# Two-layer language-model tower: embedding norms, small state-space products and first-expert logits put in another order

### Which function is being tuned?

```python
# embedding: three taps of a table, summed
out = sum_k where(valid, table_k[ids shifted by k - 1], 0)
# recurrent block; rms(t) = t / (norm(t) + 1e-6) * sqrt(128) * g, on a layer-normed input
xn = rms(x)
l1 = xn @ W1 + b1
l2 = xn @ W2 + b2
l1 = pointwise(conv9(l1))                 # along the sequence
r = sigmoid(l1 @ Wr + br); i = sigmoid(l1 @ Wi + bi)
log_a = -8 * softplus(lam) * r
a = exp(log_a); b = sqrt(1 - exp(2 * log_a)) * (i * l1)
h[t] = a[t] * h[t-1] + b[t]
x1 = h * gelu(l2) + skip
out = (gelu(m) * m) @ Wm2 + bm2 + x1      # m = rms(x1) @ Wm1 + bm1
# mixture of 8 experts, on the layer-normed x; all experts are computed
logits = xf @ Wg
topv, topi = top_k(logits, 2); gate_w = softmax(topv)
y = relu(xf @ W1[e] + b1[e]) @ W2[e] + b2[e]
y = (y - mean(y)) / sqrt(var(y) + 1e-5) * gamma[e] + beta[e]
out = sum over the two chosen experts of gate_w * y
# state-space block: needs powers of A, products C A^n ..., all from weights alone
```

### What does the change do?

- `norms_a` forms the scale with two operations ahead of the normalising where it had five; the square root of P times the variance becomes that of the variance, and the reciprocal of `std` is taken once for all groups afterwards.
- The order of embedding groups on VectorE becomes embed 0, norm 0, embed 1, norm 1, embed 2, embed 3, norm 2, norm 3; ScalarE takes the roots between the copies of the small products and the copies of the transposed groups.
- The products `q 8`, `q 12`, `fir`, `ext` and `ext2` move from the front list to behind the last gates' products; VectorE copies the first three of them out, ScalarE the last two. Products that convolution weights need (`taps`) keep their number and come a little earlier.
- VectorE centres the experts before it takes the convolution's quarter 1, multiplies by the gate of a quarter apart from the recurrence (`gate_lx`), and splits the bias `b2` in two parts with two quarters between them.
- The final normalising before the mixture has two groups ahead of the last `take_out0`; the transposes and logits of the four groups stand amid the experts' products of group 0, and the top-two search is done group by group. The exponential of the gate comes after all eight `hidden0(0, e)` on ScalarE.

```diff
...
         ssm_keys = [("pow", 0), ("q", 0), ("pow", 1), ("q", 1), ("pow", 2), ("q", 2), ("pow", 3), ("q", 4), ("pow", 4),
-                    ("q", 8), ("pow", 5), ("q", 12), ("pow", 6), ("w_b",), ("pow", 7), ("pow", 8), ("pow", 9),
-                    ("fir",), ("ext",), ("ext2",)]
+                    ("pow", 5), ("pow", 6), ("pow", 7), ("pow", 8), ("pow", 9), ("w_b",)]
+        tail_keys = [("q", 8), ("q", 12), ("fir",)]
+        last_keys = [("ext",), ("ext2",)]
         q_width = {0: 1, 1: 1, 2: 2, 4: 4, 8: 4, 12: 4}
-        mv_keys = [(w, n) for n in range(3) for w in ("l1", "taps")] + [("l1", 3)] + [("lx", c) for c in G]
+        mv_keys = [("l1", 0), ("taps", 0), ("l1", 1), ("taps", 1), ("taps", 2), ("l1", 2), ("l1", 3)]
+        mv_keys += [("lx", c) for c in G]
         mv_keys += [("wm1", g, m) for g in G for m in range(MULT)]
...
         mq = BankQueue(nc, ctx, "for_dve", bank[4:6], mv_keys)
-        tm_keys = [("woC",)] + ssm_keys
+        tm_keys = [("woC",)] + ssm_keys + tail_keys + last_keys
         tm_keys += [("pT", g) for g in G] + [("out0", g) for g in G] + [("logit0", g) for g in G]
...
                 if first == V_A:
-                    nc.scalar.activation(nrm[:, s], mv[:, s, 1], ACT.Sqrt, scale=float(P))
+                    nc.scalar.activation(nrm[:, s], mv[:, s, 1], ACT.Sqrt)
                 nc.scalar.activation(std[:, s], mv[:, s, 1], ACT.Sqrt, bias=eps_ln).then_inc(std_ready, 1)
...
-            def ssm_copies(lo, hi):
-                for key in ssm_keys[lo:hi]:
+            def ssm_copies(keys):
+                for key in keys:
                     if key[0] == "pow":
...
                         copy_out(tm, key, w_b, NS, P)
-                    elif key[0] == "fir":
-                        copy_out(tm, key, fir, P, GC)
                     elif key[0] == "ext":
...
             copy_out(tm, ("woC",), woC[:], NS, P)
-            ssm_copies(0, 6)
+            ssm_copies(ssm_keys[0:6])
             act.wait_ge(ld_const, 32)
...
             nc.scalar.activation(lamv[:, 3:4], lamv[:, 2:3], ACT.Ln).then_inc(lam_act, 1)
-            ssm_copies(6, 14)
+            ssm_copies(ssm_keys[6:11])
             root(V_A, 0)
-            ssm_copies(14, len(ssm_keys))
-            for g in range(NG - 1):
+            ssm_copies(ssm_keys[11:])
+            take_xT("xT_a", 0, scale=column("g"))
+            root(V_A, 1)
+            take_l1(0)
+            take_taps(0)
+            take_xT("xT_a", 1, scale=column("g"))
+            root(V_A, 2)
+            take_l1(1)
+            take_taps(1)
+            root(V_A, 3)
+            take_taps(2)
+            for g in range(2, NG):
                 take_xT("xT_a", g, scale=column("g"))
-                root(V_A, g + 1)
                 take_l1(g)
-                take_taps(g)
-            take_xT("xT_a", NG - 1, scale=column("g"))
-            take_l1(NG - 1)
...
                 nc.scalar.activation(rb[:, s], rb[:, s], ACT.Sqrt, scale=-1.0, bias=1.0).then_inc(decay_ready, 1)
+            ssm_copies(last_keys)
...
-            for g in G:
-                root(V_C, g)
-            for g in G:
-                take_xT("xT_c", g)
             def hidden0(g, e):
...
-            for e in range(E0 // 4):
+            root(V_C, 0)
+            root(V_C, 1)
+            root(V_C, 2)
+            take_xT("xT_c", 0)
+            take_xT("xT_c", 1)
+            root(V_C, 3)
+            hidden0(0, 0)
+            hidden0(0, 1)
+            take_xT("xT_c", 2)
+            hidden0(0, 2)
+            hidden0(0, 3)
+            take_xT("xT_c", 3)
+            for e in range(4, E0):
                 hidden0(0, e)
...
             nc.scalar.activation(sm[:, 1, :], sm[:, 0, :], ACT.Exp).then_inc(exp0_act, 1)
-            for e in range(E0 // 4, E0):
-                hidden0(0, e)
             for i in I:
...
                 dve.wait_ge(std_ready, V_A + g + 1)
-                link(nc.vector.reciprocal(rstd[:, s], std[:, s]))
-                link(nc.vector.tensor_tensor(qs[:, s], nrm[:, s], rstd[:, s], ALU.mult))
-                link(nc.vector.tensor_scalar(qs[:, s], qs[:, s], RMS_EPS, None, ALU.add))
+                link(nc.vector.scalar_tensor_tensor(out=qs[:, s], in0=std[:, s], scalar=RMS_EPS / SQD, in1=nrm[:, s],
+                                                    op0=ALU.mult, op1=ALU.add))
                 link(nc.vector.reciprocal(qs[:, s], qs[:, s]))
-                link(nc.vector.scalar_tensor_tensor(out=qs[:, s], in0=qs[:, s], scalar=SQD, in1=rstd[:, s],
-                                                    op0=ALU.mult, op1=ALU.mult))
                 normalise(h, xn, V_A, g, scale=qs)
...
-            for g in G:
-                embed(g)
-                norms_a(g)
+            embed(0)
+            norms_a(0)
+            embed(1)
+            norms_a(1)
+            embed(2)
+            embed(3)
+            norms_a(2)
+            norms_a(3)
+            mark(nc.vector.reciprocal(rstd[:], std[:]))
             dve.wait_ge(ld_numbers, 32)
...
-            def split_b2():
+            def split_b2_high():
...
                 link(nc.vector.tensor_tensor(b2_left, b, b2_hi, ALU.subtract))
+            def split_b2_low():
                 link(nc.vector.tensor_copy(b2_mid, b2_left))
...
-            def recur(c):
+            def gate_lx(c):
...
                 link(nc.vector.tensor_tensor(ig[:, s], ig[:, s], lx[:, s], ALU.mult))
+            def recur(c):
+                s = slice(c * GC, (c + 1) * GC)
                 dve.wait_ge(decay_ready, 3 * (c + 1))
...
             normalise(h, skip, V_A, 1, scale=rstd, signal=skip_ready)
-            take_lx(0)
             normalise(h, skip, V_A, 2, scale=rstd, signal=skip_ready)
             normalise(h, skip, V_A, 3, scale=rstd, signal=skip_ready)
+            take_lx(0)
+            centre_experts()
             take_lx(1)
-            centre_experts()
+            gate_lx(0)
             recur(0)
-            split_b2()
+            split_b2_high()
             take_lx(2)
+            gate_lx(1)
             recur(1)
+            split_b2_low()
             take_lx(3)
+            gate_lx(2)
             recur(2)
+            gate_lx(3)
+            for n in (8, 12):
+                copy_out(tm, ("q", n), area_q[0:NS, n * P:(n + GT) * P], NS, GC)
+            copy_out(tm, ("fir",), fir)
             recur(3)
...
             product(1)
+            tm.taken(dve, ("ext2",))
             add_x1(0)
...
                     take_out0(g - 1)
+            normalise(h, xn, V_C, 0)
+            normalise(h, xn, V_C, 1)
             take_out0(NG - 1)
-            for g in G:
-                normalise(h, xn, V_C, g)
+            normalise(h, xn, V_C, 2)
+            normalise(h, xn, V_C, 3)
...
                 nc.vector.tensor_copy(lg0[:, g * GT:(g + 1) * GT, :], src).then_inc(tm.emptied, 1)
-            tm.taken(dve, ("logit0", NG - 1))
-            for i in I:
-                mark(nc.vector.max(top[:, i, :], lg0[:, i, :]))
-            settle()
-            for i in I:
-                mark(nc.vector.max_index(topi[:, i, :], top[:, i, :], lg0[:, i, :]))
+                tm.taken(dve, ("logit0", g))
+                for i in range(g * GT, (g + 1) * GT):
+                    mark(nc.vector.max(top[:, i, :], lg0[:, i, :]))
+                settle()
+                for i in range(g * GT, (g + 1) * GT):
+                    mark(nc.vector.max_index(topi[:, i, :], top[:, i, :], lg0[:, i, :]))
             nc.vector.tensor_tensor(sm[:, 0, :], top[:, :, 1], top[:, :, 0], ALU.subtract).then_inc(exp0_ready, 1)
...
-            def ssm_products():
-                tm.taken(pe, ("woC",))
-                for at, key in enumerate(ssm_keys):
+            def ssm_products(keys):
+                for key in keys:
                     name, i = key if len(key) == 2 else (key[0], 0)
...
                             tm.taken(pe, {1: ("q", 0), 2: ("q", 1), 4: ("q", 2), 8: ("q", 4), 12: ("q", 4)}[i])
+                        if i in (2, 4, 8):
+                            tm.taken(pe, ("pow", {2: 0, 4: 1, 8: 2}[i]))
                         src = woC[:] if i == 0 else area_q[0:NS, (i - n if i < 8 else i - 8) * P:(i if i < 8 else i - 4) * P]
...
                     elif name == "ext":
-                        tm.taken(pe, ("pow", POW_LEVELS - 1))
+                        tm.taken(pe, ("fir",))
                         dst = tm.fill(pe, key)
...
-            ssm_products()
+            tm.taken(pe, ("woC",))
+            ssm_products(ssm_keys)
             pe.wait_ge(ld_const, 32)
...
                 mm(mq.fill(pe, ("l1", g)), w_attn[:, 0, :], xT[:, g * GC:(g + 1) * GC]).then_inc(mq.filled, 1)
-                if g < NG - 1:
-                    taps(g)
+                if g == 0:
+                    taps(0)
+                if g == 1:
+                    taps(1)
+                    taps(2)
             branch(0)
...
-            tm.taken(pe, ("ext2",))
+            ssm_products(tail_keys)
```

(25 more changed lines are left out.)

### What did one profiled run look like?

How to read it: one execution, slowest core, us unless ns; L and a number is a source line. 1 busy time by engine, 2 the same in 40 slices (tenths; PEclk the granted TensorE clock), 3 DMA queues, 4 the chain that set the end, 5 groups by cost and what they waited for, 6 DMA issues and landing times.

```text
span 595.6 us, 10294 instructions
## 1 busy us (share of the span) xinstructions
PE 484.5 (81%) x2944; PEld 372.3 (63%) x2944; DVE 331.1 (56%) x1123; ACT 283.7 (48%) x896; POOL 186.4 (31%) x192
## 2 busy tenths in 40 slices
PE   5769975589689889735999397999899999999940
PEld 2444421357646657634657164668899999999940
DVE  2473693956442797999078928001355555555526
ACT  3353658554146586742113852331365655566520
POOL 6503300000000000000300001777567777777750
PEclk9998998599788898976997887998799999999985
DMA  6550000000000000086000010222111222211128
GB/s 207 149 177 0 1 1 0 1 0 1 2 1 1 0 2 0 2 353 282 1 1 2 20 61 11 60 61 59 43 46 55 58 58 53 59 52 56 55 72 321
DMA packets 11712, 35.43 MB, mean 59 GB/s; under 512 B 4721, under 2 KB 5451, under 8 KB 11147
## 3 DMA queue, kind: packets, MB, share of 16 engines
q1 hardware_dynamic: 5451, 20.23, 8.9%
q0 software_dynamic: 6208, 14.55, 8.7%
HBM read 27.36 MB, written 7.41 MB: 58 GB/s over the span
## 4 chain that ended last, share of the span: by engine, by line
PE 63%; DVE 18%; ACT 8%; issue 5%; DMA 2%; POOL 1%; SPq 1%; DVEq 0%; POOLq 0%
PE pst L1248 48%; PE pst L1590 5%; DVE sb_x_row L778 2%; PE pst L1419 2%; ACT sb_sq L643 2%; PE pst L1473 2%; DVE sb_bn L764 2%; DVE sb_early L1015 2%; ACT sb_lpad L711 2%; DMA sb_late<-ys 1%; DVE sb_h L1036 1%; ACT sb_work L633 1%; PE pst L1607 1%; POOL ys L484 1%; PE pst L1255 1%
## 5 line engine op out<-in xcount | busy, mean ns | idle before, releaser
L741 ACT ACTIVATE sb_sq<-pst,sb_b1T 128x128 f32<-128x128 f32 x316 | 90.2, 368 | 71.1 <-PE pst L1248 71.1
L1248 PE MATMUL pst<-sb_xT,sb_zc 128*128 128x128 f32 x632 | 85.7, 280 | 1.9 <-DVE sb_xT L1219 1.9
L1248 PE MATMUL pst<-sb_work,sb_sq 128*128 x632 | 84.5, 277 | 0.6 <-DVE sb_x_row L1223 0.6
L475 POOL DMA_INDIRECT sb_area<-rows,sb_row_list x56 | 54.1, 966 | 97.2 <-DVE sb_row_list L1185 80.4
L1248 PEld LDWEIGHTS pst<-sb_xT,sb_zc 128*128 128x128 f32 x632 | 78.7, 196 | 2.4 <-issue 2.3
L1248 PE MATMUL pst<-sb_xT,sb_w_e 128*128 128x512 f32 x128 | 67.9, 662 | 13.5 <-ACT sb_late L701 10.6
L1248 PEld LDWEIGHTS pst<-sb_work,sb_sq 128*128 128x128 f32 x632 | 77.8, 194 | 0.8 <-issue 0.8
L463 POOL TENSOR_TENSOR sb_h<-sb_h,sb_row 128x512 f32<-128x512 f32 x4 | 4.9, 1264 | 215.1 <-DVE sb_x_row L778 215.1
L484 POOL DMA_INDIRECT ys<-sb_area,sb_dest_list x56 | 54.6, 976 | 23.4 <-issue 11.9
L1217 DVE COPY sb_zc<-sb_early 128x512 f32 x79 | 35.4, 448 | 35.0 <-issue 31.1
L1248 PEld LDWEIGHTS pst<-sb_xT,sb_w_e 128*128 128x128 f32 x128 | 24.0, 209 | 42.3 <-ACT sb_late L701 21.4
(11 more groups left out here) (279 smaller groups left out, 849.8 us busy)
## 6 DMA issues: line engine op xcount, KB each, us to landing
sb_work<-in_ffn_w SPq DMA_DIRECT2D x1, 4096.0 KB, 14.5
sb_early<-in_ffn_w SPq DMA_DIRECT2D x1, 4096.0 KB, 12.3
sb_late<-ys SPq DMA_DIRECT2D x4, 512.0 KB, 6.5
sb_row<-in_rows SPq DMA_DIRECT2D x1, 1216.0 KB, 8.3
rows<-sb_x_row SPq DMA_DIRECT2D x1, 1152.0 KB, 6.1
sb_w_e<-in_moe_w SPq DMA_DIRECT2D x2, 512.0 KB
sb_w_e<-in_ffn_w SPq DMA_DIRECT2D x2, 512.0 KB, 4.1
sb_xT<-ys SPq DMA_DIRECT2D x2, 512.0 KB, 7.8
```

The costliest lines, as they stand in the source:

```text
L475: pool.indirect_dma_start(out=xin(n), out_offset=None, in_=rows_dram[0:T, :], in_offset=bass.IndirectOffsetOnAxis(ap=row_list[:, n:n + 1], ...
L741: ins = nc.scalar.activation(hT[:, n % 2, f, :], bank[4 + n % 2][:, f * P:(f + 1) * P], ACT.Gelu, bias=b1T[:, bass.ds(e * FC + f, 1)])
L1248: return nc.tensor.matmul(out_, lhsT, rhs, start=start, stop=stop)
```

### What were the times without the change?

| | before |
|---|---|
| median of 3 runs | 602.38 us (600.87 to 602.69) |
| profiled execution | 597.82 us, span 595.6 us |
| granted TensorE clock, mean | 0.894 of full speed |
| busy: TensorE, VectorE, ScalarE, GpSimd | 81%, 56%, 48%, 31% |
| chain that ended last | PE 63%, DVE 18%, ACT 8%, issue 5% |

### What was expected?

TensorE was taken to bound the kernel over the span, but to wait for others in the three changed stretches. The terms summed as 602.4 - 10 - 4 + 0.5 - 6 = 582.9 us; forecast 583 us, range 577 to 591.

### Did it help?

The edit saved 4.5% of the run time.

The changed kernel took 572.33 us (median of 5 runs, 571.36 to 576.81), the kernel before 602.38 us beside it. By these two medians it is 30.0 us less. The ratio taken from all executions is 0.9549, with a 95% interval of 0.9512 to 0.9587, which is 27 us less, 25 to 29 by the interval. It is faster than my range, whose lower end was 577 us. The profiled execution of after took 576.81 us, the slowest of its five, with a span of 575.0 us, 20.6 us under the 595.6 us of before.

A forecast was written before the change was run, and what follows sets the result against it.

The forecast's parts named there:

- the gate's weights are needed only later: Mixture: the gate's weights come later but are needed only behind the first tiles; no cost was counted.
- The embedding: Last embedding group: VectorE starts it at about 28.3 us, its first matmul comes at 36.2 instead of 46.8; 10 us gain.
- The convolution: TensorE's 4.21 us wait for VectorE splitting the bias goes once the split has two parts; 4 us gain.
- The moved products: They fall into the some 8 us wait for the last gates and could hold the transposes by 0.5 us.
- The mixture: Interleaving 3.31 us of TensorE idle and 6.83 us of logits with the experts' products overlaps the two; 6 us gain.
- The way to the slower side: Denser start lowers the later clock, 19 us, plus some 3 us of engine waits: 605 us; chance of slower 0.03.

The follow-up runs named there:

- the front part of the change: New embedding-group order, roots in place, shorter scale, `q 8` to `ext2` behind the last gates, all else as the kernel before: 591.09 us, ratio 0.985.

### Why the direction was right and the time fell below the range

**The main cause.** The kernel became faster because TensorE, which carries most of the chain that ended last, stands idle less and runs part of its work at a higher clock. All of the gain lies ahead of the transposes of the gate's weights; what follows, some 412 us, did not change beyond its spread. In the profiled executions TensorE's idle time fell by 16.0 us (595.6 - 484.6 to 575.0 - 479.9) and its busy time by 4.6 us. From the means of the traces with and without each part, the first matmul of the last embedding group comes 8.8 us earlier (46.55 to 37.75 us). The stretch from there to the last gates' products, called the convolution below, is 7.1 us shorter (50.5 to 43.4). The stretch from the end of the feed-forward to the transposes of the gate's weights is 8.4 us shorter (12.5 less up to the first expert output, 4.1 given back). The sum is 24.3 us, and the whole change, timed a second time, took 24.3 us off (598.9 to 574.6 us; ratio 0.9593, 0.9542 to 0.9644). That the two agree to a tenth is chance: the two traces of the kernel before and the two of the whole change are 22.3 us apart in the mean of their spans. The first timing gave 30.0 us by its medians and 27 by its ratio (0.9549, 0.9512 to 0.9587). The intervals of the two ratios overlap.

**The steps that failed.** The forecast gave the lower clock no price: it took 4 us for the convolution's wait alone, where 7.1 were measured. In the mixture it took 6 us from lengths at the lower clock, where 12.5 were gained up to the first output. It also held that the gate's weights are needed only later, where 4.1 us were lost to them. With all terms as measured, the sum would still lie inside the forecast range, if only by 1 us; what carried the time below the range is told under "The level".

**The embedding: right in kind, 10 us forecast, 8.8 measured.** In this stretch TensorE does not wait much less (its idle time went from 16.1 to 15.3 us). The start of the last group on VectorE sets the end of the stretch, and part of the small products left it: TensorE was busy for 30.7 us in it before and for 22.7 after. I had VectorE start the last group at 28.3 us as soon as its rows had landed; it started at 28.01. But I carried the 6.85 us from there to the first matmul over from before with 1 us added for one more norm, and it took 9.97. The last two groups now come close together. TensorE and ScalarE take one behind the other, and the product of group 2 (2.08 us at a granted clock of 0.50) and ScalarE's 1.12 us for it stand ahead of group 3. With only the front part of the change that matmul came at 37.63 us, the same. The term was 1.2 us too large.

**The convolution: this term was mis-sized, 4 us forecast, 7.1 measured.** I counted the wait of 4.21 us, in which VectorE split the bias ahead of the third quarter, and saw that the matmuls behind it ran slowly, but gave that no price. From the end of the wait to the last gates' products the kernels with the wait took 9.75 to 11.03 us, those without it 7.87. With only the old order on VectorE put back into the changed kernel (experts centred behind quarter 1, gate products inside the recurrence, bias split in one piece) the median rose by 5.8 us, to 580.4 us. The wait of 4.22 us was back, the sixteen matmuls between it and the last gates' products took 10.88 us instead of 7.87, and the granted clock over them was 0.74 instead of 1.00. The 7.1 us are a mean over all traces with and without the wait; the two of the kernel before against the two of the changed kernel give 5.4 us. Which of the three edits on VectorE removes how much of the wait was not told apart. The Trainium skill says in "TensorE: Matmul & The Clock Gate", section "Part 1: The HAM clock gate", that the default state is throttled and activity releases it; here the traces agree, as only the kernels whose TensorE had just stood still for 4.2 us show slow matmuls at this place.

**The moved products: forecast 0.5 us of cost, measured none.** From the last gates to the first transposes it took 10.56 us where TensorE stood idle for 8.6 of them, and 10.45 to 10.52 us with the five products `q 8` to `ext2` in that gap.

**The mixture: 6 us forecast, 8.4 measured, from two errors.** The gain up to the first expert output was 12.5 us (26.0 to 13.6). I named an idle time of 3.31 us and 6.83 us of logits that could overlap with the experts' first products, and took 6 us from them. These are lengths of before, where the stretch of 26 us ran at a granted clock of 0.74; with transposes and logits amid the experts' products it ran at 1.00. Each row has the stretch, its length, the busy time (and instructions) of TensorE, of its weight load, of VectorE, ScalarE and GpSimd, and then TensorE's granted clock; first before:

```profile
150.50:176.50 26.00, 19.68 (x65) 12.57 (x64) 13.27 (x91) 9.32 (x15) 0.00 (x0) 0.74 0.01 1
```

then after:

```profile
136.00:149.50 13.50, 12.63 (x64) 7.89 (x62) 9.52 (x75) 7.92 (x14) 0.00 (x0) 1.00 0.01 2
```

Busy time alone fell by 7.05 us, from 19.68 to 12.63 us, for nearly the same instructions, and idle time by 5.45 us, from 6.32 to 0.87. In the kernel before the lower clock outlasted the pauses. The granted clock was 1.00 over the idle time ahead of the transposes and 0.70 over the transposes. Over the logits it was 0.50, though TensorE had no idle time there:

```profile
158.46:165.14 6.68, 6.68 (x33) 6.68 (x33) 0.57 (x3) 0.59 (x1) 0.00 (x0) 0.50 0.02 4
```

It stayed at 0.50 until 169.0 us, in the experts' first products, and was 1.00 from 171.8 us on. The new order takes away both the idle time and the closed block of logits; which of the two brought the clock up was not told apart.

Against this gain stands a step that failed outright: I wrote that the gate's weights are needed only behind the first tiles. TensorE needs them there, but VectorE takes the first expert outputs behind them in its own list. The last logits now end 2.7 us ahead of the first output instead of 11.2, and behind them come the top-two search, the exponential and the weights. So the first output is taken 3.9 us behind its start instead of 1.3, and up to the transposes of the weights 4.1 us are lost. With only the mixture's new order in the kernel of before that stretch took 12.4 us against 8.3. That the exponential stands behind all eight first products explains at most 1.2 us of it: VectorE gave its input at 148.25 us, and ScalarE was free at 149.4. A table load of 1.28 us follows in ScalarE's list. The Trainium skill, "ScalarE: Activation LUTs", section "What ACT_TABLE_LOAD costs", gives about 1283 ns for the load itself, and the trace agrees. The section's drain of about 1380 ns on top does not show here, as the load began 0.02 us behind the instruction before it and the exponential 0.01 us behind the load. That another order on VectorE would win the 4.1 us back was not tried.

**The level.** My sum took 19.5 us off; the stretches give 24.3. From 602.38 us that would be 578.1 us, just inside the range of 577 to 591, and 5.8 us above the measured 572.3. Of these, 3.5 us are in the kernel before, whose median was 602.4 us in the first timing and 598.9 in the second, and 2.3 in the changed kernel, 572.3 and 574.6 us. Four of the five executions of the changed kernel in the first timing took 571.4 to 574.0 us at a mean clock of 0.901 to 0.904, while the second timing gave 573.3 to 575.7 at 0.89 to 0.899. The kernel before spread from 596.2 to 602.4 us beside the experiments, with clocks of 0.880 to 0.897. So the last 5.8 us are of the size of the spread from one timing to another, and no stretch of a trace shows a gain there. The four fast executions were not profiled: why both medians fell on the side that widens the gap stays open, and the miss of the range hangs on that as much as on the terms.

**The way to the slower side** did not happen: I had feared 19 us from a lower clock where TensorE carries most of the chain and 3 us of new waits. The mean clock of the changed kernel (0.890 to 0.904) is not below that of the kernel before (0.880 to 0.897), and the long stretch behind the changed parts took 410.8 and 414.4 us before, 413.1 and 412.2 after.

### What carries over to other kernels?

Price a wait of a TensorE that bounds the kernel with the slow matmuls behind it, not by its bracket alone: here 4.2 us of wait came with 1.9 to 3.2 us more. Read the granted clock of a stretch before pricing its rows: a stretch at 0.74 is worth more than its idle time when another order lets it run at 1.00, here 7.05 us of busy time beside 5.45 us of idle time. When a result is moved behind other work, follow the list of the engine that consumes it, and ask what else stands behind it there.

### What I had not expected of the hardware

The same instructions behind the same wait do not take the same time from one execution to the next. The six matmuls of 512 columns at the head of the convolution took 4.35 us in one trace of the kernel before and 2.84 in the other, and 5.49 in three of the variants, with nothing changed in them; the four behind the wait of 4.21 us took 2.69 and 3.78 us in the two traces of before. The section of the Trainium skill named above ("TensorE: Matmul & The Clock Gate", "Part 1: The HAM clock gate") says that the number of slow matmuls is run-variable, and these traces agree. A single pair of traces can therefore be off by several us at this size of kernel: what lies behind the changed parts took 410.8 and 414.4 us in the two traces of before, and 409.1 to 414.4 us over all eight.
